# Macaron block on eight cores: the first 144 tokens of attention are divided and projected early, with their heads added in PSUM

## What was changed

- The 128 tokens of the first half and the 16 extra ones now lie together in `zq` (144 columns for each head). For each of their five groups SyncE copies the sums of exponentials (row 0 of `zq`) to 16 partitions (`sums`), VectorE inverts them (`inverse`), SyncE puts them in one row (`line`) and spreads that row to 128 partitions (`spread`), and VectorE multiplies the group's weighted sums by it (`divide`).
- The projection of these tokens (`early`) adds the 16 heads in one PSUM bank, with `fo` as the weights and 144 columns moving; ScalarE copies the bank out, `back` transposes it in two matmuls, and VectorE adds it to `xo` and `xe`. The 32 head additions of these tokens on VectorE, two additions of the odd heads, and `ze` are gone.
- The last 128 tokens keep `oproj`, with the reciprocals as steps of their own (`recip`).
- For the end jobs K begins once the first of the copies of the transposed tile is there, and its second half and R wait for the others; epsilon is added on VectorE instead of GpSimd.
- The programs of all engines are reordered; `warm` has 45 matmuls instead of 58.

```diff
-WARM = [15, 2, 3, 6, 4, 3, 11, 2, 3, 3, 3, 3]
+WARM = [13, 2, 3, 4, 3, 3, 4, 3, 2, 2, 3, 3]
...
-LAST_TILE_START = 3 * OP_USES - sum(heads[0] >= HH for heads in OP_HEADS)
-OP_TILES = (0, 2, 1)
+LAST_HEADS_START = sum(heads[0] < HH for heads in OP_HEADS)
+EARLY = [m for m, g in enumerate(GROUPS) if g == JOINED or g[1] <= HR]
+EARLY_TOKENS = HR * OWN + NB
+EARLY_PARTS = 4
+EARLY_LINES = 4
+EARLY_BANK = 7
...
 PROGRAMS = {
     "pe": """
+        warm warm warm warm T1 warm K R T1 V K R G T1 V T1 warm T2 G Q K R Q V T2 Q K piece piece Q
+        piece warm piece R V row piece Q piece Q piece T2 warm piece scores scores piece M warm piece av
+        piece row M piece piece av scores piece T2 piece scores piece scores piece Q piece Q piece av
...
+        scores scores av oproj scores scores av av oproj av av scores scores av early scores scores
+        early av scores scores av av scores early av early scores av scores back av av av av av oproj
+        oproj oproj oproj warm T1 K warm V warm T1 R K R V
...
-        own row row own row row row row own own row row out out
+        row row own own sums row sums row line spread own row own sums row sums row sums line spread
+        line line spread spread line row spread out out
...
+def early_tokens(e):
+
+    g = GROUPS[EARLY[e]]
+    return slice(HR * OWN, EARLY_TOKENS) if g == JOINED else slice(g[0] * OWN, g[1] * OWN)
+
+
+def early_width(e):
+
+    return early_tokens(e).stop - early_tokens(e).start
...
-        zo = sb("zo", [C, 2, H, HR * OWN])
-        ze = sb("ze", [C, H + TB // NB - 1, NB])
+        zo = sb("zo", [C, H, HR * OWN])
+        zq = sb("zq", [C, H, EARLY_TOKENS])
+        den_h = sb("den_h", [H, len(EARLY), 2 * OWN])
+        inv_h = sb("inv_h", [H, len(EARLY), 2 * OWN])
...
+        inv_row = wqk[0:1, :, :, :].rearrange("o w p c -> o (w p c)").rearrange("o (e n) -> o e n", e=EARLY_LINES)
+        inv_all = wqd[:, :, :].rearrange("p h c -> p (h c)").rearrange("p (e n) -> p e n", e=2)
+        eo = wkd[:, :, :].rearrange("p h c -> p (h c)")
...
-            return F_BANKS[n % 2] if n < 2 * OP_USES else (6, 7, 4, 5, 0, 1)[n % OP_USES]
+            return (6, 7, 6, 7, 4, 5)[n]
...
+                elif step == "sums":
+
+                    sp.wait_ge(s_z, EARLY[n] + 1)
+                    sp.dma_start(den_h[:, n, 0:early_width(n)], zq[0:1, :, early_tokens(n)]).then_inc(d_den[n], 16)
+                elif step == "line":
+
+                    sp.wait_ge(s_inv, n + 1)
+                    if n >= EARLY_LINES:
+                        sp.wait_ge(d_all[n - EARLY_LINES], 16)
+                    width = early_width(n)
+                    line = inv_row[0:1, n % EARLY_LINES, 0:H * width].rearrange("o (h t) -> o h t", t=width)
+                    sp.dma_start(line, inv_h[:, n, 0:width]).then_inc(d_inv[n], 16)
+                elif step == "spread":
+
+                    sp.wait_ge(d_inv[n], 16)
+                    wait(sp, s_norm, n - 1)
+                    width = H * early_width(n)
+                    sp.dma_start(inv_all[:, n % 2, 0:width], inv_row[0:1, n % EARLY_LINES, None, 0:width].to_broadcast([1, C, width]))\
+                        .then_inc(d_all[n], 16)
...
+                        if n in END_JOBS and step == "R":
+                            pe.wait_ge(s_xb, n - END_JOBS[0] + 1)
...
+                            if n in END_JOBS and i == 1:
+                                pe.wait_ge(s_xb, n - END_JOBS[0] + 1)
...
+                elif step == "early":
+
+                    per = H // EARLY_PARTS
+                    if n == 0:
+                        take(EARLY_BANK, s_eo, 1)
+                        pe.wait_ge(s_Mev, FOLDS)
+                        pe.wait_ge(s_norm, len(EARLY))
+                    for h in range(per * n, per * n + per):
+                        mm = pe.matmul(ps[:, EARLY_BANK, 0:EARLY_TOKENS], fo[:, h, 0:C], zq[:, h, :],
+                                       start=h == 0, stop=h == H - 1)
+                    if n == EARLY_PARTS - 1:
+                        mm.then_inc(s_ep, 1)
+                elif step == "back":
+
+                    bank = take(EARLY_BANK, s_early, 2)
+                    pe.wait_ge(s_eo, 1)
+                    pe.transpose(bank[:, 0:C], eo[:, 0:HR * OWN], ident[:, :])
+                    pe.transpose(bank[0:NB, C:2 * C], eo[:, HR * OWN:EARLY_TOKENS], ident[:, :]).then_inc(s_eb, 1)
                 elif step == "oproj":
 
-                    t = OP_TILES[n // OP_USES]
-                    heads = op_heads(n)
-                    bank = take(op_bank(n), s_acc, SUMS * (n // OP_USES) + heads[-1] + 1)
-                    if n == LAST_TILE_START:
+                    heads = OP_HEADS[n]
+                    bank = take(op_bank(n), s_acc, heads[-1] + 1)
+                    if n == LAST_HEADS_START:
                         pe.wait_ge(s_z_first, 1)
                     else:
                         pe.wait_ge(s_z, weighted_sums(n) + 1)
                     pe.wait_ge(s_Mev, FOLDS)
                     for i, h in enumerate(heads):
-                        left = ze[:, h:h + TB // NB, :].rearrange("c h r -> c (h r)") if t == 2 else zo[:, t, h, :]
-                        mm = pe.matmul(bank[0:left.shape[1], i * MW:(i + 1) * MW], left, fo[:, h, :],
-                                       start=True, stop=True)
+                        mm = pe.matmul(bank[:, i * MW:(i + 1) * MW], zo[:, h, :], fo[:, h, :], start=True, stop=True)
...
-                        act.activation(x3[:, half, 0, :], bank[:, 0:TB], ACT.Copy)
+                        act.activation(x3[:, half, 0, :], bank[:, 0:TB], ACT.Copy).then_inc(s_xT, 1)
                         before = x3[:, :, 1, :].rearrange("c h (r p) -> c h r p", p=OWN)
                         mm = act.activation(before[:, half, :, 1:], bank[:, 0:TB].rearrange(
                             "c (r p) -> c r p", p=OWN)[:, :, :-1], ACT.Copy)
                         if half == 0:
                             mm = act.activation(before[:, :, :, 0], bank[:, TB:TB + NB].rearrange(
                                 "c (h r) -> c h r", h=2), ACT.Copy)
-                        mm.then_inc(s_xT, 1)
+                        mm.then_inc(s_xb, 1)
...
+                    act.wait_ge(s_ep, 1)
+                    act.activation(eo[:, 0:EARLY_TOKENS], ps[:, EARLY_BANK, 0:EARLY_TOKENS], ACT.Copy).then_inc(s_eo, 1)
...
-                        dve.wait_ge(s_acc, SUMS * (2 if n == END_JOBS[0] else 3))
+                        dve.wait_ge(*((s_early, 2) if n == END_JOBS[0] else (s_acc, SUMS)))
...
+                    if n in END_JOBS:
+                        dve.wait_ge(s_mv[kind], n + 1)
+                        for i in range(len(tiles)):
+                            rows = tiles[i][0].shape[0]
+                            mm = dve.tensor_scalar(ve[0:rows, k, n, i:i + 1], mv[0:rows, k, n, i, 1:2], EPS, None, ALU.add)
+                        mm.then_inc(s_ve[kind], 1)
...
+                elif step == "inverse":
+
+                    dve.wait_ge(d_den[n], 16)
+                    width = early_width(n)
+                    if GROUPS[EARLY[n]] == JOINED:
+                        dve.tensor_scalar(den_h[:, n, 0:width], den_h[:, n, 0:width], TINY, None, ALU.max)\
+                            .then_inc(s_some, 1)
+                        dve.wait_ge(s_some, 1)
+                    dve.reciprocal(inv_h[:, n, 0:width], den_h[:, n, 0:width]).then_inc(s_inv, 1)
+                elif step == "divide":
+
+                    dve.wait_ge(d_all[n], 16)
+                    width = early_width(n)
+                    z = zq[:, :, early_tokens(n)]
+                    by = inv_all[:, n % 2, 0:H * width].rearrange("c (h t) -> c h t", t=width)
+                    dve.tensor_tensor(z, z, by, ALU.mult).then_inc(s_norm, 1)
+                elif step == "early":
+
+                    dve.wait_ge(s_eb, 1)
+                    for job in KEY_JOBS:
+                        dve.wait_ge(d_own[job], 16 * (KEY_BLOCKS[job][1] - KEY_BLOCKS[job][0] + 1))
+                    dve.tensor_tensor(xo[:, 0, :], xo[:, 0, :], ps[:, EARLY_BANK, 0:C], ALU.add).then_inc(s_early, 1)
+                    dve.tensor_tensor(xe[:, :], xe[:, :], ps[0:NB, EARLY_BANK, C:2 * C], ALU.add).then_inc(s_early, 1)
+                elif step == "recip":
+
+                    heads = OP_HEADS[n]
+                    sums = ps[:, op_bank(n), 0:len(heads) * MW].rearrange("p (h m) -> p h m", m=MW)[:, :, C]
+                    dve.wait_ge(s_op, n + 1)
+                    dve.reciprocal(rz[:, heads[0]:heads[-1] + 1], sums).then_inc(s_rz, 1)
...
```

More of the change, by code:

```diff
@@ new lines @@
+        warm warm warm warm T1 warm K R T1 V K R G T1 V T1 warm T2 G Q K R Q V T2 Q K piece piece Q
+        piece warm piece R V row piece Q piece Q piece T2 warm piece scores scores piece M warm piece av
+        piece row M piece piece av scores piece T2 piece scores piece scores piece Q piece Q piece av
```

(148 more changed lines are left out.)

## What the kernel has to compute

```python
def ffn(x):                      # x is layer-normed
    x_prev = shift x by one token, zero first
    xr = mu_r * x + (1 - mu_r) * x_prev
    xk = mu_k * x + (1 - mu_k) * x_prev
    r = sigmoid(xr @ W_r.T)
    return r * (square(relu(xk @ W_k.T)) @ W_v.T)

def attn(x):                     # x is layer-normed
    q, k, v = x @ w_q, x @ w_k, x @ w_v      # per head
    a = softmax(causal(q @ k.T / sqrt(64)))
    return concat_heads(a @ v) @ w_o

x = x + 0.5 * ffn(layernorm(x))
x = x + attn(layernorm(x))
x = x + 0.5 * ffn(layernorm(x))
```

## Baseline

| | us |
|---|---|
| median of 3 runs | 199.02 |
| lowest, highest | 195.81, 213.03 |
| profiled execution, span of the slowest core | 195.6 |
| spans of the 8 cores in it | 192.1 to 195.6 |

### Its profile

The page is one execution under the profiler, slowest core; times in us unless marked ns, Lnnn a source line. Parts: engine busy times, 40 slices in busy tenths (PEclk is TensorE's granted clock), DMA queues, the critical chain, the costliest instruction groups (busy, mean ns, idle before and its releaser), DMA issues.

```text
span 195.6 us, 3988 instructions; the slowest of 8 cores (192.1 to 195.6 us)
## 1 busy us (share of the span) xinstructions
PE 187.4 (96%) x1087; PEld 153.5 (78%) x1087; DVE 153.7 (79%) x473; ACT 119.6 (61%) x293; POOL 89.9 (46%) x139
## 2 busy tenths in 40 slices
PE   7799995999999999999999999999999999999994
PEld 2377765788888888788888887889998888899953
DVE  0586888799988978999989986969689968648662
ACT  3357772246598868755367657586679258768423
POOL 6269744022466276432365325334363227756310
PEclk9999998899999999999999999999999999999999
DMA  4980000000000000000000000000000000000000
GB/s 72 328 278 12 7 0 0 0 7 0 0 5 8 0 0 3 0 0 7 0 0 0 0 3 0 9 7 3 2 0 3 0 2 0 3 0 2 3 0 27
DMA packets 2352, 3.88 MB, mean 20 GB/s; under 512 B 750, under 2 KB 1692, under 8 KB 2076
## 3 DMA queue, kind: packets, MB, share of 16 engines
q1 hardware_dynamic: 2332, 3.63, 6.2%
HBM read 3.35 MB, written 0.13 MB: 18 GB/s over the span
## 4 chain that ended last, share of the span: by engine, by line
PE 89%; DVE 3%; DMA 2%; issue 2%; ACT 1%; POOL 1%; POOLq 0%; SPq 0%
PE ps L575 9%; PE ps L599 9%; PE ps L614 9%; PE ps L610 9%; PE ps L611 9%; PE ps L601 9%; PE ps L600 9%; PE ps L563 6%; PE ps L628 5%; PE ps L522 3%; PE ps L529 3%; PE ps L489 3%; PE ps L517 3%; PE ps L553 2%; DMA xk<-x_slab 2%
## 5 line engine op out<-in xcount | busy, mean ns | idle before, releaser
L1005 POOL TENSOR_TENSOR p_parts<-prob,p_parts 128x192 fp32r<-128x192 f32 (+9 forms) x88 | 59.8, 682 | 70.0 <-ACT p_parts L735 69.3
L734 ACT ACTIVATE prob<-ps 128x512 f32<-128x512 f32 (+8 forms) x88 | 46.2, 525 | 36.1 <-PE ps L601 14.6
L869 DVE TENSOR_REDUCE most<-ps 128x1 f32<-128x512 f32 (+3 forms) x86 | 51.6, 612 | 5.9 <-PE ps L575 4.4
L735 ACT ACTIVATE p_parts<-ps 128x512 fp32r<-128x512 f32 (+8 forms) x88 | 46.2, 525 | 0.0
L895 DVE TENSOR_TENSOR p_parts<-prob,p_parts 128x320 fp32r<-128x320 f32 (+8 forms) x76 | 32.9, 447 | 10.1 <-ACT p_parts L735 9.8
L599 PE MATMUL ps<-qh,xh 128*128 128x512 f32 (+8 forms) x88 | 32.2, 366 | 0.0
L610 PE MATMUL ps<-p_parts,vh 128*128 128x512 f32 (+8 forms) x88 | 31.8, 362 | 0.0
L611 PE MATMUL ps<-p_parts,vl 128*128 128x512 f32 (+8 forms) x88 | 31.3, 356 | 0.0
L614 PE MATMUL ps<-p_parts,vh 128*128 128x512 f32 (+8 forms) x88 | 31.3, 355 | 0.0
L601 PE MATMUL ps<-ql,xh 128*128 128x512 f32 (+8 forms) x88 | 31.2, 355 | 0.0
L600 PE MATMUL ps<-qh,xl 128*128 128x512 f32 (+8 forms) x88 | 31.1, 354 | 0.0
(11 more groups left out here) (118 smaller groups left out, 267.7 us busy)
## 6 DMA issues: line engine op xcount, KB each, us to landing
wqk<-w_qk SPq DMA_DIRECT2D x1, 1024.0 KB, 9.6
wvo<-w_vo SPq DMA_DIRECT2D x1, 1024.0 KB, 11.6
xk<-x_slab SPq DMA_DIRECT2D x3, 256.0 KB, 5.0
xk<-x_slab SPq DMA_DIRECT2D x2, 128.0 KB, 3.3
xo<-xk SPq DMA_DIRECT2D x16, 8.0 KB
wf<-w_ffn SPq DMA_DIRECT2D x1, 192.0 KB, 4.2
y<-xo SPq DMA_DIRECT2D x2, 64.0 KB, 1.6
qh<-mrow SPq DMA_DIRECT2D x7, 2.0 KB
```

The source lines that it names most:

```text
L734: act.activation(prob[:, n % NE, off:end], bank, ACT.Exp, scale=SCALE)
L735: act.activation(ph[:, n % NP, off:end], bank, ACT.Exp, scale=SCALE).then_inc(s_ex, 1)
L869: dve.tensor_reduce(most[:, m % 2, tile, part:part + 1], ps[:, mx_bank((step, n)), 0:keys], AX.X, ALU.max).then_inc(s_rd, 1)
L1005: pool.tensor_tensor(pl[tile], prob[whole], ph[tile].bitcast(F32), ALU.subtract).then_inc(s_pp, 1)
```

## Forecast, written ahead of the run

TensorE was taken to bound the kernel; 2.5 us from its work, 0.8 from the tail and 0.6 from the start make 3.9 us off the undisturbed 195.8, so 191.9 us, with 188.5 to 197.0 in 8 of 10 cases.

## Measured

Run time went up by 10.4%.

| | before | after |
|---|---|---|
| median, us | 198.07 (4 runs) | 219.12 (4 runs) |
| lowest to highest, us | 195.81 to 213.03 | 216.03 to 222.26 |
| span of the slowest core in the profiled execution, us | 195.6 | 214.2 |
| PE busy, us | 187.4 (96%) | 182.5 (85%) |
| DVE busy, us | 153.7 | 147.8 |

The ratio of the times is 1.1038, with a 95% interval of 1.0893 to 1.1182: the change makes the kernel slower by 10%. In some executions part of the cores is slowed by a few per cent, and all ratios with an interval here leave these out, so they differ a little from the ratio of the medians. TensorE and VectorE do less work than before, by 4.9 and 5.9 us, and the span is 18.6 us longer.

A forecast was written before the change was run, and what follows sets the result against it.

The forecast's parts named there:

- 2.5 us by the early projection: Attention: TensorE loses about 2.5 us as 144 early tokens are projected with 32 instructions and two transposes (3.5 and 0.3 us).
- fifteen small transfers: Attention: the new transfers on SyncE that the five divisions wait for, claimed to have tens of microseconds; no loss counted.
- the sum: Whole kernel: gains of 2.5, 0.8 and 0.6 us, together 3.9 us from the undisturbed 195.8.
- The rival: SyncE's queue: rows wait behind new transfers, or fewer warm-ups lower clock; up to 5 us, 198; over 2% slower 0.11.
- The tail: End jobs: earlier K, no epsilon hop, reciprocals put ahead and the first end job finished earlier give 0.8 us.
- The hop of epsilon: Tail: the epsilon step costs a hop to GpSimd of 0.31 us before the power; removing it is part of 0.8 us.
- The start: Before the attention: 13 of 58 warm-ups go, most of the others fill waits that remain; 0.6 us gained.

## Afterwards

### Why the prediction was wrong

The main cause of the outcome: each of the five spreads (the transfers that copy a row of inverted sums to all 128 partitions) reads up to 2 KB of one single SBUF partition 128 times, and in this way moves 26 to 29 GB/s. One of 256 KB took 11.9 us in the median from issue to landing, 20.6 us behind another one, and four of the five are issued from 146 to 183 us. The `row` transfer for the last attention group (the maxima that its scores need), whose data were ready at 153.6 us, was issued behind three of them, and TensorE went on at 180.0. TensorE stood still for 19.3 us, and lost some 1.3 us more at the lower clock and 3.0 us where it waited for the low parts (`p_parts`) of VectorE, which itself stood 8.1 us at two of the divisions. With the same bytes in the same packets read from 128 partitions (other numbers as divisors, so only its time counts) a spread landed in 2.4 us, and the kernel took 193.71 us where the kernel before took 197.75 (ratio 0.9746, interval 0.9667 to 0.9824) and the changed kernel 219.12.

Step by step:

- **TensorE bounds the kernel, so work taken from it shortens the span, 2.5 us by the early projection, unless the new steps open a wait.** They opened one. The saving itself was as forecast: with the source of the spreads changed, the stretch from the first scores to the last weighted sums took 132.6 us against 135.0 before, 2.4 us less, and TensorE was busy in 132.2 of them. The early projection cost 0.11 us for each instruction, as reckoned.
- **"The divisions wait for fifteen small transfers, but these have tens of microseconds."** This is the step that failed, and it carried the forecast. The transfers were called small; the source of a spread is 2 KB, but it writes 256 KB, and it was given no duration at all, so the wait that it opens stood at nothing in the sum. The nearest rows of the page before are loads from DRAM to all partitions (`w_qk` are weights, `x_slab` is input):

```profile
wqk<-w_qk SPq DMA_DIRECT2D x1, 1024.0 KB, 9.6
...
xk<-x_slab SPq DMA_DIRECT2D x3, 256.0 KB, 5.0
```

They would have misled as well: the spread took 11.9 us for 256 KB. Nor had they tens of microseconds: four of the five spreads are issued after 146 us, in a kernel whose attention ends at 183 us.
- **The rival: the row transfers share SyncE's queue in order with the new ones; up to 5 us come back, and the kernel takes 198 us.** (Up to 5 us on top of the forecast 191.9 give 196.9, not 198.) The mechanism was right as far as it went, its size was not: the wait was 19.3 us, not up to 5, because it was sized without the duration of a spread. Two spreads were issued from 158.8 us and the row behind them; at the 28 GB/s that the DMA engines moved from 160 to 178 us, their 262,144 bytes each take 9.4 us, 19 us together, an estimate, and TensorE, ready for the row at 160.6 us, went on at 180.0. It also had only half of the mechanism: the divisions (VectorE's multiplications by what a spread brings) wait for the spreads too, whatever the place of the row.
- **The tail: 0.8 us.** It gave 0.2 us (12.1 against 12.3 from the last weighted sum to the end). The hop of epsilon shrank from 0.31 us, the distance of its start from that of the power on GpSimd, to 0.24 (207.57 to 207.81). K, the first product of the last job, no longer waits for the second copy, but on TensorE it now stands behind R of the first end job: from the transposition of the tile (T1) to K took 0.92 us before and 0.76 after. From the first reciprocal to the statistics VectorE took 4.09 us against 3.87, probably as the scaling of the first end job now stands between its head additions.
- **The start: 0.6 us.** It gave more: the first scores began at 44.3 us against 48.3 before. These two cores are not alike: in the stretch from 30 to 45 us the granted clock is 1.00 where it was 0.89 before, which is a part of these 4.0 us. Over the cores whose clock was 1.00 in the first 50 us the first scores began at 45.7 us in the mean before (five cores, 44.8 to 46.7) and at 43.0 after (seven cores, 42.0 to 44.3), 2.7 us earlier. With the source of the spreads changed they began at 46.0 us, 2.3 us earlier than before, on cores with the same mean clock of 0.97. Which of the reordering and the shorter warm-ups did it was not tried. Without the slow spreads the span of the slowest core was 4.9 us shorter than before (190.7 against 195.6), where the sum gave 3.9: the small tail was hidden by a start that had been sized too low, which is luck.

The DMA row of the changed kernel has 26 to 28 GB/s in the slices that the late spreads fill, with the 16 DMA engines 80 to 90% busy; with the same spreads read from 128 partitions one slice has 111 GB/s. The Trainium skill, page "SBUF — State Buffer", section "Door 1: The DMA port swizzle (why `[64,N]` ≈ `[32,N]`)", says that the bandwidth depends on how many of the 16 ports the partitions reach, and that one port gives about 27 GB/s: the traces agree, with these 26 to 28 GB/s. By that page's 27 GB/s an estimate for 256 KB is 9.7 us; spreads queued one behind the other landed 9.1 and 9.8 us apart, in the kernel before with three added. The runs here don't tell one partition from a few partitions of one port, nor either from reading the same 2 KB of SBUF 128 times; with the row in DRAM, also read 128 times, a spread landed in 4.1 us and the kernel took 195.11 us.

That the place of the row was not the cause by itself was shown by moving it ahead of three spreads: 215.35 us, since VectorE then stood 25.8 us at the divisions, and TensorE 17.7 us behind it. That the spreads alone are enough was shown by adding three of them to the kernel before: 211.11 us against 197.75. Whether the row would have escaped if the spreads had been issued from another engine's queue was not tried.

The lower clock is a part of the loss. In the idle stretch the granted clock falls to 0.50, and from 180 to 185 us it is 0.69 on the mean. The timeline of the changed kernel has two matmuls of 256 columns 0.21 us apart at 1.2 GHz, and 0.12 us apart at 2.4 GHz two and a half microseconds later:

```profile
180.75 0.41 PE L646 MATMUL ps<-qh,xh 128*128 128x256 f32 x1
...
180.96 0.42 PE L647 MATMUL ps<-qh,xl 128*128 128x256 f32 x1
...
183.21 0.28 PE L646 MATMUL ps<-qh,xh 128*128 128x256 f32 x1
...
183.33 0.28 PE L647 MATMUL ps<-qh,xl 128*128 128x256 f32 x1
```

Over the 3.1 us from 180.0 to 183.1 that loses some 1.3 us, an estimate by these distances.

### What to carry to other kernels

Size a transfer by the bytes that it writes and by how many partitions it reads them from, never by its source tile, and give it a duration before it is called small. A transfer that is slow is paid by all that stands behind it in the same queue, and then by all that stands behind its consumer in that engine's order; moving one victim ahead only passes the wait to the next one. To copy one row to all partitions, going through DRAM (4.1 us for 256 KB here) was faster than from one partition (11.9 us).

### What the runs showed of the hardware that had not been expected

- A spread from one partition keeps the DMA engines busy 83 to 91% of the time while it moves 26 to 29 GB/s. A busy DMA row says that transfers are under way, not that much is moved.
- The issue of a transfer takes longer when transfers ahead of it are slow: 6.85 and 8.67 us for the two small ones behind two spreads, where the same two took 0.56 and 0.66 us with the spreads read from 128 partitions. SyncE's own instruction is then held: it came to the second only at 167.00 us, when the issue of the first was over, though the data of the second had been ready since 153.6 us.
